# Reordering sums, scalings, masks and exponentials in an attention stage, and a table fetch in the expert stage behind it

### Which function is being tuned?

```python
q = l2norm(x @ Wq.T per head) * q_scale        # norm over each head of 128
k = l2norm(x @ Wk.T per head) * k_scale
sim = where(mask, (q * 8) @ [k_prev, k].T, min)
o = (softmax(sim) @ [v_prev, v]) * sigmoid(x @ Wg.T + bg)
x = layernorm(x + o @ Wo.T)
w, idx = top_k(softmax(x @ gate_w.T), 2)
y = sum over the two chosen experts e of w_e * (silu(x @ w1[e].T) * (x @ w3[e].T)) @ w2[e].T
z = (silu(x @ ws1.T) * (x @ ws3.T)) @ ws2.T
out = layernorm(x + y + z)
```

### What does the change do?

In the first stage: VectorE does both `heads_low` calls right after the first scaling; the masks of the second head group come together before the scaling of k0 instead of around it; the block transpose becomes a function of its own behind the scaling; the gate scaling of the second group stands ahead of the scaling of q1. ScalarE waits for each head's mask before its exponential, not for four, and squares q1 after the second group's exponentials. Behind the stage: two of the first three token loads are issued ahead of the shared weights' load; the slot table is fetched before the first accumulating stores, which move behind it one step apart; the table is read and the first expert rows are gathered one step earlier (`SLOT_Q`); the first result scatter moves a step later, behind the last accumulating store. The amount of arithmetic and data is the same.

```diff
-        SLOT_Q = S1 - 3
+        SLOT_Q = S1 - 4
 # sync engine, end of the first stage
             sp.wait_ge(ss_s, 4 * NT)
+            for q in range(2):
+                load(q, q)
             sp.dma_start(sh_raw[:, :, :], w13T[E, :, :].rearrange("(c p) n -> p c n", p=P)).then_inc(sh_in, 16)
-            for q in range(3):
-                load(q, q)
+            load(2, 2)
             weights(0)
 # gpsimd: z_store, slot_table, step of the second stage
                 pool.wait_ge(*taken(k, k0))
+                if k0 >= 4:
+                    pool.wait_ge(*stored(k - 4, k0 - 4))
                 pool.dma_start(eo_d[k * P:(k + 1) * P, :], result(k0), accum_op=ALU.add).then_inc(eo_out[k0 % 4], 16)
...
             table_constants()
-            z_store(0, 0)
             scatter_records(NG - 1, range(G))
-            z_store(1, 1)
...
+            slot_table()
+            z_store(0, 0)
+            z_store(1, 1)
...
             def step(q, q0):
-                if kind(q0 + 4) == "ex" and q0 + 4 > S1 + 1:
+                if kind(q0 + 4) == "ex":
                     gather(q + 4, q0 + 4)
-                if q0 >= 4 and q0 - 2 < S1:
-                    z_store(q0 - 2, q0 - 2)
-                if q0 + 3 == S1:
-                    for i in x2_out:
-                        pool.wait_ge(i, 32 * NT // 2)
-                    gather(q + 3, q0 + 3)
-                    gather(q + 4, q0 + 4)
-                if q0 == 6:
-                    slot_table()
-                if kind(q0 - 1) == "ex":
+                if q0 - 1 < S1:
+                    z_store(q0 - 1, q0 - 1)
+                if q0 == S1 + 2:
+                    scatter_results(q - 2, q0 - 2)
+                if kind(q0 - 1) == "ex" and q0 > S1 + 1:
                     scatter_results(q - 1, q0 - 1)
 # scalar engine
             def exps(u, g):
-                act.wait_ge(masked, 8 * u + 4 * g + 4)
                 for h in range(g * HPG, (g + 1) * HPG):
+                    act.wait_ge(masked, 8 * u + h + 1)
                     ins = act.activation(pp[:, h, :], pp[:, h, :], ACT.Exp, bias=neg_mx[:, h:h + 1], scale=-1.0,
                                          accum_out=esum[:, h:h + 1])
...
                     squares(s, 1, 4 * s + 1)
-                    squares(s, 2, 4 * s + 2)
                 if attn_on:
                     exps(u, 1)
                 if not first:
+                    squares(s, 2, 4 * s + 2)
                     squares(s, 3, 4 * s + 3)
 # vector engine: the transpose leaves scale() and becomes turn_blocks()
-                if j % 2:
-                    dve.wait_ge(scaled, n + 1)
...
+            def turn_blocks(s, g, attn_on):
+
+                dve.wait_ge(scaled, 4 * s + 2 * g + 2)
+                if attn_on or g:
+                    settled(dve)
+                    dve.wait_ge(tq_out, 32 * s + 16 * g)
+                dve.transpose(tq[:, :, :, :].rearrange("p b n c -> p n b c"),
+                              qkn[:, :, :].rearrange("p j (h b c) -> p (j h) b c", b=B, c=R)).then_inc(tq_s, 1)
...
 # vector engine, step of the first stage
                 scale(s, 0, attn_on)
                 if attn_on:
                     heads_low(u, 0, u_first)
+                    heads_low(u, 1, u_first)
                 if out_on:
                     add_rows(w, par, 0)
...
                     row_stats(w, par, w_first)
                 if attn_on:
                     mask_max(u, 0, 1 - par, u_first)
-                    heads_low(u, 1, u_first)
                 if out_on:
                     finish_rows(w, par, j)
                 sums(s, 1)
                 if attn_on:
                     gate_scale(u, 0, u_first)
-                    mask_max(u, 1, 1 - par, u_first, (0,))
+                    mask_max(u, 1, 1 - par, u_first)
                 scale(s, 1, attn_on)
-                if attn_on:
-                    mask_max(u, 1, 1 - par, u_first, (1,))
+                turn_blocks(s, 0, attn_on)
                 sums(s, 2)
-                scale(s, 2, attn_on)
                 if attn_on:
                     gate_scale(u, 1, u_first)
+                scale(s, 2, attn_on)
                 sums(s, 3)
                 scale(s, 3, attn_on)
+                turn_blocks(s, 1, attn_on)
 # vector engine, second stage
-                if kind(q0 + 4) == "ex" and q0 + 4 > S1 + 1:
-                    gather_index(q + 4, q0 + 4)
-                if q0 + 3 == S1:
+                if q0 + 4 == S1:
                     dve.wait_ge(idx_s, 1)
-                    gather_index(q + 3, q0 + 3)
+                if kind(q0 + 4) == "ex":
                     gather_index(q + 4, q0 + 4)
```

More of the change, by code:

```diff
@@ L1631, in first_tile @@
                 scale(0, 1, False)
+                turn_blocks(0, 0, False)
                 weight_low(4)
@@ L1636, in first_tile @@
                 scale(0, 3, False)
+                turn_blocks(0, 1, False)
                 add_gate(0, 0, True, True)
```

### What did one profiled run look like?

The page is one execution under the profiler, slowest core; times in us unless marked ns, Lnnn a source line. Parts: engine busy times, 40 slices in busy tenths (PEclk is TensorE's granted clock), DMA queues, the critical chain, the costliest instruction groups (busy, mean ns, idle before and its releaser), DMA issues.

```text
span 1606.8 us, 32103 instructions
## 1 busy us (share of the span) xinstructions
PE 1527.2 (95%) x9138; PEld 1325.0 (82%) x9139; DVE 983.4 (61%) x2563; ACT 760.9 (47%) x1690; POOL 762.6 (47%) x701
## 2 busy tenths in 40 slices
PE   7799999999999999999999999989899999999997
PEld 5688888888888888888888888878678888888886
DVE  5556665666566666666566665657655555555476
ACT  4444444444444444444444444446555555555454
POOL 3343444354453544445444444353255555555376
PEclk9899999999999999999999999999999999999999
DMA  7433333233323333233323333259688888888995
GB/s 280 155 99 105 113 105 104 86 122 100 118 85 106 113 103 102 86 123 100 112 89 110 112 105 98 91 164 263 131 215 215 223 218 218 223 215 214 273 368 199
DMA packets 147042, 243.41 MB, mean 151 GB/s; under 512 B 16862, under 2 KB 66526, under 8 KB 146416
## 3 DMA queue, kind: packets, MB, share of 16 engines
q1 hardware_dynamic: 125440, 201.89, 38.9%
q0 software_dynamic: 20064, 40.86, 13.5%
q10 hardware_dynamic: 1488, 0.04, 0.1%
HBM read 161.59 MB, written 90.58 MB: 157 GB/s over the span
## 4 chain that ended last, share of the span: by engine, by line
PE 51%; issue 21%; POOL 7%; DMA 7%; ACT 6%; DVE 5%; SPq 1%; POOLq 0%; ACTq 0%; DVEq 0%
PE bank L1308 16%; PE bank L1231 14%; PE bank L1372 7%; PE bank L1259 6%; PE bank L1395 3%; PE bank L1207 2%; POOL rnorm L774 2%; POOL kTl L789 2%; ACT qkT L987 2%; ACT kTh L993 2%; PE bank L1359 2%; DVE qkn L1551 2%; POOL pp L780 1%; PE bank L1242 1%; DMA qk_d<-tq 1%
## 5 line engine op out<-in xcount | busy, mean ns | idle before, releaser
L1308 PE MATMUL bank<-wh,xh 128*128 128x512 f32 (+2 forms) x896 | 340.0, 379 | 36.1 <-DVE qkn L1551 34.7
L1308 PE MATMUL bank<-wl,xh 128*128 128x512 f32 (+2 forms) x896 | 328.1, 366 | 0.0
L1308 PE MATMUL bank<-wh,xl 128*128 128x512 f32 (+2 forms) x896 | 327.6, 366 | 0.0
L774 POOL TENSOR_TENSOR rnorm<-ssmax,nhalf 128x4 f32<-128x4 f32 x128 | 131.8, 1030 | 406.9 <-DVE ssmax L1543 401.6
L1308 PEld LDWEIGHTS bank<-wh,xh 128*128 128x128 f32 x896 | 170.6, 190 | 80.3 <-DVE qkn L1551 55.2
L999 ACT ACTIVATE pp<-pp,neg_mx 128x256 f32<-128x256 f32 x256 | 127.2, 498 | 195.3 <-DVE neg_mx L1581 195.3
L1308 PEld LDWEIGHTS bank<-wh,xl 128*128 128x128 f32 x896 | 170.2, 190 | 28.7
L1308 PEld LDWEIGHTS bank<-wl,xh 128*128 128x128 f32 x896 | 170.6, 190 | 21.4
L1551 DVE TENSOR_TENSOR qkn<-bank,rnorm 128x512 f32<-128x512 f32 x128 | 88.5, 691 | 112.7 <-POOL rnorm L774 112.6
L1014 ACT ACTIVATE oh<-bank 128x512 fp32r<-128x512 f32 x64 | 38.3, 599 | 243.3 <-PE bank L1372 243.3
L1538 DVE TENSOR_REDUCE ssum<-sq 128x4 f32<-128x512 f32 x128 | 87.6, 684 | 100.2 <-ACT sq L975 96.5
(11 more groups left out here) (225 smaller groups left out, 3772.0 us busy)
## 6 DMA issues: line engine op xcount, KB each, us to landing
w_raw<-in_w2T SPq DMA_DIRECT2D x71, 512.0 KB
qk_d<-tq SPq DMA_DIRECT2D x64, 512.0 KB, 2.6
qkT<-qk_d SPq DMA_DIRECT2D x256, 128.0 KB, 2.9
eo_d<-zero_d SPq DMA_DIRECT2D x36, 256.0 KB, 3.0
xt<-in_xT SPq DMA_DIRECT2D x33, 256.0 KB, 3.2
xr<-in_x SPq DMA_DIRECT2D x32, 256.0 KB, 2.7
x_d<-xr SPq DMA_DIRECT2D x32, 256.0 KB, 2.1
eo_d<-xr SPq DMA_DIRECT2D x32, 256.0 KB, 2.3
```

What stands on the lines that cost most here:

```text
L774: pool.tensor_tensor(rnorm[:, :], ssmax[:, :], nhalf[:, :], ALU.pow).then_inc(rn_s, 1)
L1308: mm = pe.matmul(b[:, 0:n], a[:, par, c, :], wt[:, c, cols], start=(c == 0 and k == 0), stop=(c == DC - 1 and k == 2))
```

### How long did it take before?

| what | value |
|---|---|
| median of 3 runs | 1605.72 us (1605.27 to 1608.08) |
| the profiled execution's own time | 1608.55 us |
| its span | 1606.8 us |
| TensorE busy | 1527.2 us (95%) |
| VectorE busy | 983.4 us (61%) |
| ScalarE busy | 760.9 us (47%) |
| GpSimd busy | 762.6 us (47%) |
| mean DMA rate | 151 GB/s |

### What happened to the run time?

The edit saved 2.3% of the run time.

The changed kernel takes 1571.69 us (median; 1567.18 to 1572.43) against 1606.9 us of the kernel before in the same comparison: a ratio of 0.9774, 95% interval 0.9751 to 0.9797, 35 us less between the medians. The forecast was 1580 us, 1567 to 1595.

The account below looks back on a forecast made before the run. TensorE was taken to bound the kernel where most of the change acts; about 22 us from bank waits in the tiles plus 4 us at the seam, 26 us in all, gave 1580 us, range 1567 to 1595.

Parts of the forecast that it names:

- TensorE's wait for a scaled bank is what can be won: First stage: TensorE's only sizeable idle time is waiting for VectorE to scale q or k out of its bank, 34.7 us.
- 0.75 us per tile, 22 us in all: First stage: of two bank waits, mean 0.57 us, in each of 30 tiles, 0.75 us per tile goes, about 22 us.
- the sum of q1 starts 0.8 us earlier: First-stage tile, VectorE: two masks leave the sum's path but the transpose still precedes it; some 0.8 us earlier, not 1.5.
- the masks move into time that VectorE spent waiting: First-stage tile: the second pair of masks runs before the scaling of k0, in time VectorE spent waiting; no separate size.
- 4 us at the seam: Seam of the stages: first token load loses most of its 4.2 us wait, slot table part of 5.1; 4 us gained.
- The other side: Stores delay first expert tiles by 10 us, masks delay the next projection 0.7 us per tile: about 1612 us; slower: 0.04.

### Why was the prediction right on the outcome, and where its steps were off?

TensorE projects q0, k0, q1, k1 and v0 in this order; ScalarE squares each projected q and k, VectorE sums the squares, GpSimd takes the power, and VectorE scales q or k out of its bank; k1 needs the bank of k0, v0 that of q1.

The main cause: ScalarE starts each exponential when the mask of its own head is there, where it had waited for the masks of four heads. This alone, put into the kernel before, took it to 1575.08 us, a ratio of 0.9777 (0.9749 to 0.9805), where the whole change gives 0.9774 (0.9751 to 0.9797). The first exponential starts 0.46 us after the first mask and no longer 1.51 us after it; the squares of k0 stand behind four exponentials in ScalarE's order and come 1.04 us earlier, measured from the first mask; sum, power and scaling of k0 and then the sum and scaling of q1 follow; and TensorE finds the bank for its next projection free sooner: its waits for such a bank fell from 34.7 to 12.1 us in all.

**That TensorE's wait for a scaled bank is what can be won: right, but the recorded idle time is not all of it.** With the whole change the wait fell from 34.7 to 5.9 us, and the time of a tile from 32.76 to 31.65 us.

**0.75 us per tile, 22 us in all: the right mechanism, too small a term.** A tile became 1.11 us shorter. The forecast went by the idle time that the profile records ahead of these matmuls, 1.15 us per tile, and counted two thirds of it as removed. But that column counts only from the modelled end of the matmul ahead. The starts in the kernel before show it: the last matmuls ahead of k1 and the first of k1, then the eight transposes and the first matmul of v0.

```profile
324.41 0.39 PE L1308 MATMUL bank<-wl,xh 128*128 128x512 f32 x1
324.64 0.40 PE L1308 MATMUL bank<-wh,xl 128*128 128x512 f32 x1
325.22 0.50 PE L1308 MATMUL bank<-wh,xh 128*128 128x512 f32 x1 [0.18 <-DVE qkn L1551]
...
328.12 1.04 PE L1359 MATMUL bank<-ident,pp 128*128 128x128 f32 x8
330.08 0.50 PE L1308 MATMUL bank<-wh,xh 128*128 128x512 f32 x1 [0.92 <-DVE qkn L1551]
```

Matmuls of this kind start every 0.23 us and are shown 0.40 us long. From 324.64 to 325.22 it is 0.58 us, so 0.35 us are lost where the idle column has 0.18. The eight transposes take 0.87 us in the profile's chain of waits; from 328.12 to 330.08 it is 1.96 us, so 1.09 us are lost, where the column has 0.92. The same places in the kernel after:

```profile
314.84 0.40 PE L1308 MATMUL bank<-wh,xl 128*128 128x512 f32 x1
315.17 0.50 PE L1308 MATMUL bank<-wh,xh 128*128 128x512 f32 x1
...
318.07 1.03 PE L1359 MATMUL bank<-ident,pp 128*128 128x128 f32 x8
319.33 0.50 PE L1308 MATMUL bank<-wh,xh 128*128 128x512 f32 x1 [0.22 <-DVE qkn L1551]
```

Here 0.33 - 0.23 = 0.10 us and 1.26 - 0.87 = 0.39 us are lost. A third loss of before had no idle time on the matmul side at all: the scores of the second head group came late, as VectorE made the low parts of their heads behind the masks.

```profile
320.26 0.40 PE L1308 MATMUL bank<-wh,xl 128*128 128x512 f32 x1
320.55 0.38 PE L1344 MATMUL bank<-kTh,qTh 128*128 128x256 f32 x1
320.77 0.28 PE L1344 MATMUL bank<-kTl,qTh 128*128 128x256 f32 x1
```

The first of these scores starts 0.29 us after a matmul that normally gives way after 0.23 us, and the second 0.22 us later where 0.12 us is usual: 0.16 us. With the low parts made ahead of the masks it is gone (starts at 310.63, 310.86 and 310.97); with VectorE's old order put back it is there again, 0.17 us. By the starts a tile lost 0.35 + 1.09 + 0.16 = 1.60 us before and loses 0.10 + 0.39 = 0.49 us after. The difference is 1.11 us, by which a tile became shorter: about two thirds of the loss went, as had been counted, but of a loss of 1.60 and not 1.15 us. With the waits per head alone the same working gives a loss of 0.68 us, 0.92 less than before, where a tile became 1.00 us shorter: it holds to about 0.1 us. The Trainium skill says in "Perfetto Trace Analysis", in the section "Tensor Engine Instruction (MATMUL, LD_WEIGHTS)", that the profiler estimates the end of such an instruction from its size and a delay of SBUF and does not observe it. These rows agree, with matmuls shown 0.40 us long that start 0.23 us apart. The same page of the Trainium skill says under "Identifying the Most-Contended Engine" that the busy share of matmuls is not a good measure of how close TensorE is to its roofline. That agrees too: the kernel before shows 3.5% idle from 300 to 1040 us, and 1.60 of 32.76 us are 4.9%.

**That the sum of q1 starts 0.8 us earlier, because two masks no longer stand between the transpose and this sum: the size was near, by luck, and the reason failed.** Measured from the start of q1's last matmul the sum went from 2.60 us (324.64 to 327.24) to 1.68 us (314.84 to 316.52), 0.92 us earlier. But in the kernel before with the waits per head alone, where the two masks still stand there, it starts 1.56 us after that matmul (317.04 to 318.60), 1.04 us earlier. The rows are q1's last matmul, the second of the two masks and the sum:

```profile
317.04 0.39 PE L1308 MATMUL bank<-wh,xl 128*128 128x512 f32 x1
...
318.25 0.42 DVE L1581 CUSTOM_DVE_ANT_0 pp<-bank,mask 128x256 f32<-128x256 f32 x1
...
318.60 0.68 DVE L1538 TENSOR_REDUCE ssum<-sq 128x4 f32<-128x512 f32 x1
```

**That the masks move into time that VectorE spent waiting: wrong.** The forecast named the masks' place first and the start per head second. In the kernel after, the power of k0 ends at 313.77 (312.75 + 1.02), but VectorE runs its four masks until 314.43 and only then scales k0, 0.66 us later:

```profile
312.75 1.02 POOL L775 TENSOR_TENSOR rnorm<-ssmax,nhalf 128x4 f32<-128x4 f32 x1 [3.52 <-DVE ssmax L1543]
...
314.43 0.69 DVE L1551 TENSOR_TENSOR qkn<-bank,rnorm 128x512 f32<-128x512 f32 x1
```

In the kernel before, with two masks there, it scaled k0 0.03 us after the power (323.42 + 1.02 = 324.44):

```profile
323.42 1.02 POOL L774 TENSOR_TENSOR rnorm<-ssmax,nhalf 128x4 f32<-128x4 f32 x1 [4.55 <-DVE ssmax L1543]
...
324.47 0.69 DVE L1551 TENSOR_TENSOR qkn<-bank,rnorm 128x512 f32<-128x512 f32 x1
```

So the new place takes from the chain ahead of the scaling about what it gives behind it. A tile takes 31.76 us with the waits per head alone and 31.65 us with the whole change: with the start per head in place, all the other changes to the first stage are worth 0.11 of 1.11 us. Without it they do not carry the gain. With VectorE's new order and ScalarE's old part the kernel took 1602.88 us, ratio 0.9957: the wait mostly moved from v0 to k1, as the four masks now stood ahead of the scaling of k0. With all of the change but the start per head it took 1624.49 us, 1% slower than the kernel before.

**4 us at the seam, where the second stage begins with token loads and the slot table: not shown.** With the old seam and the new first stage the kernel took 1568.95 us, ratio 0.9760 (0.9736 to 0.9783), the same as the whole change within the intervals. The token load no longer holds TensorE up in the kernel after, but the low part of the shared weights, made from a load that now follows two token loads, does so for 3.7 us, where the token load did for 4.2 us; the slot table is read one step earlier and is still awaited for 5.9 us, against 5.1 us.

**The other side, stores that hold up the expert tiles and masks that delay k1:** no loss of either kind shows in the time. The masks do delay the scaling of k0, by the 0.66 us above, near the 0.7 us that was feared; but the start per head brings k0's squares 1.04 us earlier, so TensorE does not wait longer for k1. It did so where the start per head was missing (0.97 us in one tile). From the last gate exponential to the end the kernel after took 540.2 us, the kernel before 541.6 us.

So the total came out 8 us (1580 to 1571.69) below the forecast, because a term for the tiles that was 12 us too small (22 against 34.3) stood beside one for the seam of 4 us that is not shown. That these two errors partly cancel is luck.

### What carries over to other kernels?

When an engine works through a list in program order, a wait for a group in front of its first item delays all that stands behind, also what has nothing to do with that group; a wait per item in the loop gave 33 us here, with ScalarE's busy time unchanged (760.9 and 761.1 us). To size what a wait on TensorE is worth, use the distance between starts of matmuls, or the period of an instruction that runs once per tile: idle time as recorded was 1.1 us per tile here, the loss 1.6 us. New orders on two engines have to be judged together: of the whole change, ScalarE's part undone alone gave back most of the gain (1602.88 us) and VectorE's order undone alone more than the gain (1636.18 us), while one line, the wait per head, gave nearly all of it without either new order. So each mixture has to be followed through both lists.

### What did the runs show of the hardware?

With VectorE's old order put back into the changed kernel (1636.18 us), TensorE's granted clock fell inside the first stage: it is 0.98 from 300 to 1000 us, where it is 1.00 in the kernels before and after. The windows view of two adjacent stretches of that kernel:

```profile
core 0: us, PE busy (x) PEld busy (x) DVE busy (x) ACT busy (x) POOL busy (x), PEclk, DMA share, GB/s
504.00:508.00 4.00, 2.14 (x7) 1.67 (x7) 2.73 (x5) 1.39 (x3) 2.76 (x2) 0.83 0.45 131
508.00:512.00 4.00, 4.00 (x22) 3.44 (x21) 2.10 (x3) 0.00 (x0) 3.19 (x5) 0.74 0.00 0
```

Ahead of it TensorE had waited 1.86 us for v0; then matmuls that start 0.23 us apart at 2.4 GHz started 0.43 us apart from 506.81 to 509.80, as at 1.2 GHz. Such a wait is not always followed by a fall: one of 1.86 us ended at 979.58, and the clock stays at 1.00 from 960 to 1000 us.

By the starts this kernel loses 1.90 us at v0 and 0.17 us at the scores, 0.47 us per tile more than the kernel before, but its tile is 0.89 us longer (33.65 against 32.76). Most of the rest is the lower clock. The gate's exponential, once per tile, shows it: the first of these two tiles has the fall, the second has none.

```profile
488.46 0.19 ACT L1033 ACTIVATE ez<-zb 128x8 f32<-128x8 f32 x1
...
523.15 0.19 ACT L1033 ACTIVATE ez<-zb 128x8 f32<-128x8 f32 x1
...
556.32 0.19 ACT L1033 ACTIVATE ez<-zb 128x8 f32<-128x8 f32 x1
```

The tile with the fall took 34.69 us, the one without 33.17 us, 1.52 us less. Nine such tiles lie between 200 and 950 us; at 1.5 us each they add 0.44 us to the mean of the 31. In the kernel without the waits per head, where the waits are more but none is over 1.3 us, the granted clock of the steady part (300 to 1000 us) stays at 1.00.
